# Third layer of a graph network: edge rows put into buckets of source nodes, and summed from there by one-hot products

**Profiler page.** One profiled execution on the slowest core, in us unless ns is written; L12 is line 12 of the kernel. 1 busy time (PEld: TensorE's weight loads), 2 busy tenths in 40 slices (PEclk: granted clock), 3 DMA queues, 4 the chain that ended last, 5 costly groups with the idle time before them and its releaser, 6 DMA issues. The chain is left out here.

```text
span 10791.7 us, 78044 instructions
## 1 busy us (share of the span) xinstructions
PE 4616.2 (43%) x15982; PEld 2932.7 (27%) x15982; DVE 4368.2 (40%) x7068; ACT 2255.1 (21%) x3460; POOL 7715.0 (71%) x6875
## 2 busy tenths in 40 slices
PE   0077777777057777777522222222222222222221
PEld 0033343333023333333312222222222222222221
DVE  3433444444323333343344444444444444444445
ACT  0033343334023333333311001001010010010010
POOL 5666666665666666666557888888888888888884
PEclk9988777878567777777755555555555555555555
DMA  8233333333233333333202333333333333333333
GB/s 300 75 92 93 93 98 92 95 95 92 74 75 90 90 89 91 84 91 87 74 28 43 35 37 37 35 37 37 35 37 35 37 37 35 37 37 35 37 37 72
DMA packets 720256, 736.86 MB, mean 68 GB/s; under 512 B 384442, under 2 KB 472394, under 8 KB 718890
## 3 DMA queue, kind: packets, MB, share of 16 engines
q0 software_dynamic: 398432, 244.82, 19.0%
q1 hardware_dynamic: 312520, 426.93, 12.6%
q10 hardware_dynamic: 9218, 64.36, 1.5%
HBM read 494.10 MB, written 241.38 MB: 68 GB/s over the span
## 5 line engine op out<-in xcount | busy, mean ns | idle before, releaser
L651 POOL DMA_INDIRECT by_src<-arena,put_idx x1568 | 2487.1, 1586 | 483.8 <-issue 472.7
L578 POOL DMA_INDIRECT G<-h_rows,src_idx x1568 | 1555.1, 992 | 757.6 <-issue 462.4
L578 POOL DMA_INDIRECT G<-in_x,src_idx x1470 | 1444.9, 983 | 742.8 <-issue 461.6
L756 PE MATMUL ps_gv<-ident,arena 128*128 128x128 f32 x1568 | 385.8, 427 | 3716.2 <-issue 2698.4
L578 POOL DMA_INDIRECT G<-wh_rows,src_idx x1568 | 1530.9, 976 | 478.2 <-issue 446.1
L756 PEld LDWEIGHTS ps_gv<-ident,arena 128*128 128x128 f32 x1568 | 307.4, 224 | 3778.8 <-issue 2821.9
L1033 DVE TENSOR_TENSOR_SCAN xd_t<-same,xd_t,ps_inj 128x512 f32<-128x512 bf16 x588 | 750.1, 1276 | 839.5 <-remote 606.4
L708 PE MATMUL ps_gv<-attr,w_attr 65*128 65x512 f32 x1568 | 1026.5, 791 | 0.0
L711 PE MATMUL ps_gv<-arena,w_src 128*128 128x512 f32 x1568 | 1009.4, 779 | 0.0
L1175 DVE TENSOR_SCALAR put_idx<-arena,drop 128x8 int32<-128x8 f32 x196 | 45.7, 233 | 2273.6 <-DMA by_src<-arena,put_idx 2273.6
L1056 DVE TENSOR_SCALAR arena<-ps_gv 128x512 f32<-128x512 f32 x392 | 268.2, 684 | 1389.3 <-remote 1023.6
(11 more groups left out here) (162 smaller groups left out, 7055.6 us busy)
## 6 DMA issues: line engine op xcount, KB each, us to landing
inj<-first_edge_rows SPq DMA_DIRECT2D x588, 256.0 KB
running_sums<-arena SPq DMA_DIRECT2D x392, 256.0 KB
same<-same_dst SPq DMA_DIRECT2D x1176, 64.0 KB
first_edge_rows<-zeros ACTq DMA_DIRECT2D x56, 896.0 KB
attr<-in_attr_t SPq DMA_DIRECT2D x392, 128.0 KB
G<-h_rows,src_idx POOLq DMA_INDIRECT x1568
G<-wh_rows,src_idx POOLq DMA_INDIRECT x1568
by_src<-arena,put_idx POOLq DMA_INDIRECT x1568
```

Source lines behind the costliest of these rows:

```text
L578: pool.indirect_dma_start(out_, None, table_in, bass.IndirectOffsetOnAxis(ap=index, axis=0)).then_inc(s, 16)
L651: pool.indirect_dma_start(acc_d[a], bass.IndirectOffsetOnAxis(ap=put_idx[:, g % 2, k:k + 1], axis=0), put[:, g % 2, k * D:(k + 1) * D], No ...
L756: mm = pe.transpose(spread[:, buf % 2, k], src_f[:, buf % 2, k:k + 1].to_broadcast([P, P]), ident[:])
```

**Timings so far.**

- time before, median of 3 runs: 10,782.22 us (10,777.75 to 10,794.33)
- profiled execution: time, span: 10,793.41 us, 10,791.7 us
- busy over the span: PE, DVE, ACT, POOL: 43%, 40%, 21%, 71%
- POOL busy on the third layer's adds (L651): 2,487.1 us, 1,568 of them
- POOL busy on the third layer's gathers (L578, wh_rows): 1,530.9 us, 1,568 of them
- granted TensorE clock, mean: 0.659 of full speed

**Task.**

```python
# layers 1 and 2, each followed by a norm over all nodes and a leaky relu
z = concatenate([x[dst], x[src], attr], axis=-1)
m = sigmoid(z @ Wf + bf) * softplus(z @ Ws + bs)
x = segment_sum(m, dst, num_segments=N) + x
# layer 3, row = src, col = dst
Wh = h @ W + b
Wr, Wc = Wh[row], Wh[col]
dot = sum(Wr * Wc, axis=-1)
sim = dot / maximum(nr * nc, EPS)          # nr, nc: norms of Wr and Wc
base = adj_v * sc * (row != col)           # sc = softplus(c0 * deg_v + c1)
prop_pos = segment_sum((base * relu(sim))[:, None] * Wc, row)
prop_neg = segment_sum((base * -relu(-sim))[:, None] * Wc, row)
return scale * (coeff[0] * prop_pos + coeff[1] * prop_neg + coeff[2] * Wh)
```

**Modification.** In the first layer each edge's bucket (source node modulo 98) is marked in a one-hot tile, and TensorE counts the marks; bucket starts, in units of 512 rows, follow from the counts. In the third layer a placing loop ranks each edge in its bucket (a product with a triangle of ones, carried from tile to tile), and a plain indirect DMA writes a row of 67 numbers (row of the destination, weight, squared norm, source's lane) to its counted place in a table that was zeroed during the first layer. When all are placed, a second loop loads the table in 248 units of 1,024 rows, each half of one bucket: one-hot matrices of the 128 lanes are made, turned, used to pick the sources' rows from an on-chip copy of Wh, and used again to sum the weighted rows, which VectorE adds to the node columns. The gathers, the four tables and their loading at the end are gone. The diff, cut to its core (`mark_buckets` also runs in the first layer's loop, beside `count`):

```diff
+CLASSES = 4
+CB = CLASSES * NT
+RW = D + 3
+WEIGHT_AT, NORM_AT, ROW_AT = D, D + 1, D + 2
+UNIT = 2 * COLS
+NU = 8
+UNITS = -(-(EP // COLS + NT) // (2 * NU)) * NU
+UTRIPS = UNITS // NU
+BROWS = UNITS * UNIT
+ZB = 32 * RW
...
-                def add_run(g, run):
+                def scatter_group(g):
                     h, buf = g // NB, g % NB
-
-                    if run == 0:
-                        wait(s_pidx, done(0, h, buf))
-                        wait(s_put, done(0, h, buf))
-                    for a in range(ACCS):
-                        half = a // (ACCS // 2)
-                        if a % (ACCS // 2) == 0 and (run or g):
-                            wait(s_added[half], added(h, buf, run))
-                        k = run * ACCS + a
+                    wait(s_pidx, done(0, h, buf))
+                    wait(s_norm, done(0, h, buf))
+                    wait(s_put, done(0, h, buf))
+                    for k in range(SLOTS):
                         pool.indirect_dma_start(
-                            acc_d[a], bass.IndirectOffsetOnAxis(ap=put_idx[:, g % 2, k:k + 1], axis=0),
-                            put[:, g % 2, k * D:(k + 1) * D], None, compute_op=ALU.add).then_inc(s_added[half], 16)
+                            bucket_d, bass.IndirectOffsetOnAxis(ap=put_idx[:, buf, k:k + 1], axis=0),
+                            put[:, buf, k], None).then_inc(s_added[buf], 16)
...
+            def measure_rows(h, buf):
+                wait(s_unit[buf], h * 16 + 16)
+                wait(s_outs, udone(h, buf, NB))
+                row_now = rows[buf].rearrange("p a (j f) -> p (a j) f", f=RW)[:, :, ROW_AT]
+                pool.tensor_tensor(onehot[:, buf % NB], across(lane[:], SLOTS), along(row_now, P),
+                                   ALU.subtract).then_inc(s_away, 1)
+
+            pipeline(pool, (measure_rows, 0), n=NU, trips=UTRIPS)
...
+                def count(h, buf):
+                    pe.wait_ge(s_hot, done(0, h, buf))
+                    for k in range(2):
+                        mm = pe.matmul(ps_pos[:, 0:CB], ones_b[:], hot[:, buf % 2, k * CB:(k + 1) * CB],
+                                       start=at_start(h) and buf + k == 0,
+                                       stop=isinstance(h, int) and (h, buf, k) == (TRIPS - 1, NB - 1, 1))
+                    mm.then_inc(s_counted, 1)
...
+            def place(h, buf):
+                def rank(k):
+                    if k or buf or not at_start(h):
+                        if k:
+                            pe.wait_ge(s_reached[0], done(0, h, buf))
+                        else:
+                            pe.wait_ge(s_reached[1], done(0, h, buf, 1))
+                        pe.matmul(ps_rank[k][:, 0:CB], last_row, reached[:, 1 - k], start=True, stop=False)
+                    else:
+                        pe.wait_ge(s_halves, 2)
+                        pe.matmul(ps_rank[k][:, 0:CB], last_row, flat_base, start=True, stop=False)
+                    return pe.matmul(ps_rank[k][:, 0:CB], upto[:], hot[:, buf % 2, k * CB:(k + 1) * CB],
+                                     start=False, stop=True)
+
                 turn_inj(2, h, buf)
-
-                pe.wait_ge(s_srcf, done(0, h, buf))
...
                 mm.then_inc(s_wt, 1)
+                rank(1).then_inc(s_below[1], 1)
...
+            def turn_marks(h, buf):
+                pe.wait_ge(s_onehot, udone(h, buf))
+                pe.wait_ge(s_atc, udone(h, buf, 2))
                 for k in range(SLOTS):
...
+                    mm = pe.transpose(turned_ps[:, buf % 2, k], onehot[:, buf % NB, k], ident[:])
+                mm.then_inc(s_att, 1)
...
+            def pick(h, buf):
+                if buf % NB == 0:
+                    pe.wait_ge(s_halves, 1)
+                    buckets[:] = nc.values_load_multi_w_load_instructions(
+                        bucket_at[0:1, 0, ds(h * (2 * NU) + 2 * buf, 2 * NB)], engines=(mybir.EngineType.PE,),
+                        min_val=0, max_val=(NT - 1) * (D + 1))[1]
+                    pe.wait_ge(s_whn, 1)
+                pe.wait_ge(s_atc, udone(h, buf))
+                pe.wait_ge(s_dotted, udone(h, buf, 1))
+                for a in range(2):
+                    for j in range(TILES):
+                        mm = pe.matmul(ps_two[:, a, j * (D + 1):(j + 1) * (D + 1)], onehot_t[:, buf % 2, a * TILES + j],
+                                       wh_flat[:, ds(buckets[2 * (buf % NB) + a], D + 1)], start=True, stop=True)
+                mm.then_inc(s_wr, 1)
+
+            def sum_unit(h, buf):
+                pe.wait_ge(s_wm, udone(h, buf))
+                pe.wait_ge(s_hadd, udone(h, buf, 2))
+                for a in range(2):
+                    for j in range(TILES):
+                        mm = pe.matmul(summed[buf % 2][:, a], onehot[:, buf % NB, a * TILES + j],
+                                       w_msg[:, buf % 2, a * TILES + j], start=j == 0, stop=j == TILES - 1)
+                mm.then_inc(s_outs, 1)
+
+            for buf in range(2):
+                turn_marks(0, buf)
...
+            pipeline(pe, (turn_marks, -2), (pick, 0), (sum_unit, 1), n=NU, trips=UTRIPS)
...
+                def clear_part(k):
+                    act.dma_start(bucket_parts[:, ds(k * ZB, ZB)], zeros[:, 0:ZB]).then_inc(s_bclr, 16)
...
+            def copy_ranks(h, buf):
+                for k, ranks_now in enumerate((ps_pos, ps_out)):
+                    act.wait_ge(s_below[k], done(0, h, buf))
+                    act.wait_ge(s_ranked[k], done(0, h, buf, 1))
+                    nc.scalar.copy(reached[:, k], ranks_now[:, 0:CB]).then_inc(s_reached[k], 1)
+                    if k == 0:
+                        fill_put(h, buf)
...
+                nc.scalar.copy(put[:, buf, :, 0:D], by_node(ps_g))
+                act.wait_ge(s_norm, done(0, h, buf, 1))
+                nc.scalar.activation(sq, ps_g, ACT.Square).then_inc(s_sq, 1)
+                nc.scalar.copy(put[:, buf, :, WEIGHT_AT], weight[:, cols])
+                nc.scalar.copy(put[:, buf, :, ROW_AT], row_of[:, cols]).then_inc(s_put, 1)
...
+            def make_marks(h, buf):
+                both = onehot[:, buf % NB].rearrange("p k e -> p (k e)")
+                act.wait_ge(s_away, udone(h, buf))
+                steps.then(nc.scalar.activation(both, both, ACT.Abs))
+                nc.scalar.activation(both, both, ACT.Relu, bias=1.0, scale=-1.0).then_inc(s_onehot, 1)
...
+                nc.scalar.copy(onehot_t[:, buf % 2].rearrange("p k e -> p (k e)"),
+                               ps_gv[:, buf % 2].rearrange("p k c -> p (k c)")).then_inc(s_atc, 1)
...
+                nc.scalar.activation(dots[:, 1], dots[:, 1], ACT.Sqrt).then_inc(s_nn, 1)
...
+            def mark_buckets(rnd, h, buf):
+
+                if rnd == 0:
+                    dve.wait_ge(s_counted, done(0, h, buf, 2))
+                at = ds(h * (NB * SLOTS) + buf * SLOTS, SLOTS)
+                v.tensor_tensor(hot[:, buf % 2].rearrange("p (k t) -> p k t", t=NT), across(lane_b[:, 0:NT], SLOTS),
+                                along(bucket[:, at], NT), ALU.is_equal).then_inc(s_hot, 1)
...
+                    mark_buckets(1, i, buf)
                     carry_dst(2, i, buf)
...
+                        dve.wait_ge(s_reached[k], done(0, i, buf))
+                        dve.wait_ge(s_hot, done(1, i, buf))
+                        v.tensor_tensor(ranks[:, k], reached[:, k], hot[:, buf % 2, k * CB:(k + 1) * CB],
+                                        ALU.mult).then_inc(s_ranked[k], 1)
+                        dve.wait_ge(s_ranked[k], done(0, i, buf))
+                        then(v.tensor_reduce(pos[:, k * CLASSES:(k + 1) * CLASSES],
+                                             ranks[:, k].rearrange("p (c t) -> p c t", t=NT), AX.X, ALU.add))
+                    put_free(dve, i, buf)
+                    v.tensor_scalar(put_idx[:, buf], pos, 0.0, None, ALU.add).then_inc(s_pidx, 1)
                     dve.wait_ge(s_sq, done(0, i, buf))
...
+                    v.tensor_reduce(put[:, buf, :, NORM_AT], by_node(sq), AX.X, ALU.add).then_inc(s_norm, 1)
...
+            def weigh(h, buf):
+                now = rows[buf].rearrange("p a (j f) -> p a j f", f=RW)
+                flat = rows[buf].rearrange("p a (j f) -> p (a j) f", f=RW)
+                picked = ps_two[:, :, 0:TILES * (D + 1)].rearrange("p a (j f) -> p a j f", f=D + 1)
+
+                def two_halves(t):
+                    return t.rearrange("p (a j) -> p a j", a=2)
+
+                dve.wait_ge(s_wr, udone(h, buf))
+                dve.wait_ge(s_unit[buf], h * 16 + 16)
+                then(v.tensor_tensor(two_halves(dots[:, 0]), picked[:, :, :, D], now[:, :, :, NORM_AT], ALU.mult))
+                v.tensor_scalar(dots[:, 1], dots[:, 0], SIM_EPS * SIM_EPS, None, ALU.max).then_inc(s_n2, 1)
+                v.tensor_tensor(prod.rearrange("p (a j) f -> p a j f", a=2), picked[:, :, :, 0:D], now[:, :, :, 0:D],
```

(197 more changed lines are left out.)

165 lines of the change are left out of this document (65 added, 100 removed).

**Predicted.** GpSimd was taken to set the pace of the third layer's old loop and of placing. The terms 5,739 + 100 + 2,150 + 1,740 + 130 gave about 9,860 us, range 9,400 to 10,450.

**Outcome.** Slower: a run takes 7.1% more time than it did.

The changed kernel took 11,551.2 us (median of 8 runs, 11,538.1 to 11,567.1) where the kernel before took 10,785.1 us beside it: a ratio of 1.0709, 95% interval 1.0697 to 1.0721. It is 7.1% slower. The profiled execution has a span of 11,572.9 us, against 10,791.7 us before.

The account below looks back on a forecast made before the run.

Parts of the forecast that it names:

- The summing loop: New second loop of the third layer: 248 units of 1,024 rows at 7 us a unit, 1,740 us.
- The way to be slower: Summing loop: hand-offs don't overlap, some 13 us a unit, 3,220 us, ending near 11,340 us; chance of slower 0.06.
- its work, put at 5.5 to 6.5 us: VectorE per summing unit: two 0.69 us passes, one like reduction, small steps and register loads, 5.5 to 6.5 us.
- GpSimd's subtraction: In each unit of the summing loop, guessed at 2 to 3 us.
- ScalarE's passes: In each unit of the summing loop, three passes of 1.06 us.
- TensorE's products: Per summing unit, eight transposes, picks and sums: 2.0 + 2.9 + 2.9 = 7.8 us, less if its clock rises.
- Placing: Third layer's first loop: eight plain scatters a group, GpSimd the limit at 10.8 us a group, about 2,150 us.
- Marks and counts in the first layer: First layer: up to 1 us more in each of 196 groups on VectorE and TensorE, 100 us.

**Why the prediction was wrong.**

The forecast was 9,860 us and a faster kernel; it came to 11,551 us. By its terms:

- **The summing loop (248 units of 1,024 rows) was put at 7 us a unit, 1,740 us; it took 13.3 us a unit, 3,278 us.** This is the step that failed, and the 1,540 us here are nearly the whole miss of 1,691 us. The forecast took the busiest engine's work as the loop's pace, a little less even than its own 7.8 us for TensorE, and put the wait for a buffer's return at nothing. What set it was a ring through three engines: a sum on TensorE gives a one-hot buffer back, GpSimd subtracts into it (1.91 us), ScalarE makes the marks in two passes (2.14 us), and TensorE turns, picks and sums (8.7 us), 13.02 us in all with no overlap, since the turn was placed directly after the sum that it had to wait for. With the turn placed one unit later in TensorE's order and nothing else changed, the kernel took 10,118 us and the loop 1,840 us, 7.45 us a unit: some 1,430 us of the time are this order of work alone, and without it the change was 6.3% faster than the kernel before (10,802 us beside it). With one of ScalarE's two passes of 1.06 us left out instead, 1.03 us came off each unit, as a link of a ring must give.
- **The way to be slower had the right size and the wrong chain.** It named 13 us a unit, for hand-offs from turning to picking to weighing to summing that don't overlap. Those overlapped: TensorE ran its three sets of products back to back, and VectorE weighed beside them; its work, put at 5.5 to 6.5 us, was 3.8 us a unit. The gap stood ahead of the turn. That 11,340 us came near the 11,551 us measured is luck.
- **GpSimd's subtraction was guessed at 2 to 3 us and ScalarE's passes at 1.06 us each; they took 1.91 us and 1.06 us.** These sizes were about right, and were then set aside because neither engine is busy for long; in a ring each counts in full. The Trainium skill, "GPSIMD Engine Reference", section 3.1, has 4,497 ns for a two-input operation over 2,048 elements, so an estimate of 2.25 us for these 1,024; the trace shows 1.91 us.
- **TensorE's products were put at 7.8 us a unit, less if the clock rose; they took 8.7 us in the ring.** Picking and summing were 3.5 us each and not 2.9 us. The 2.9 us came from a mean of 363 ns for one instruction in the kernel before, where the shortest took 274 ns and half of them 421 ns or more; in the ring the mean was 412 to 418 ns, at a granted clock of 0.50, with TensorE waiting 4.4 us in each unit. With the turn moved the wait was gone, the granted clock was 0.70, and the 7 us of the forecast was nearly met at 7.45 us: TensorE worked for 6.6 us of that.
- **Placing was put at 2,150 us and took 2,463 us.** GpSimd's issuing was the larger part of the limit, as forecast: with half the scatters the loop took 1,536 us. The scatters themselves cost what was said (1.00 us and 0.30 us of issue, 10.4 us a group); the 2.2 us beyond that are waits of GpSimd for the next group, 443 us over the loop, for which the forecast had no term; their cause stays open.
- **Marks and counts in the first layer were put at 100 us and cost nothing** that can be seen: the third layer's first scatter starts at 5,735 us, against 5,739 us before.

**What to carry to other kernels.**

For a software pipeline over several engines, write down for each buffer who frees it, who fills it and who takes it next, and count the steps between the free and the take in the order of the engine that does both: with zero steps between, the work of every engine on the way adds up, however idle each of them looks. A deeper look-ahead is not safer when the number of buffers stays: the turn two units ahead with four buffers had no slack, the turn one ahead had a whole unit. An engine's idle time of the same length before the same instruction in every step can be the sign of such a ring; a run that shortens one link, or moves one step, tells whether it is. One index can be worth more than a tuned instruction.

**What the runs showed of the hardware that was not expected.**

TensorE's semaphore updates reached the others late in the placing loop of the change as made, in which GpSimd issues scatters in bursts. Of the 141 recorded updates that say "rows turned", 58 came more than 2 us after the (modelled) end of the last transpose, a tenth of all about 11 us or more; with half the scatters none of 136 did. At 6,909.5 us, for example, such an update is recorded, and ScalarE's copy starts there after a wait of 7.94 us, though the transposes had run from 6,896.0 to 6,897.2 us; GpSimd's last scatter of that burst had ended at 6,908.4 us. In the kernel before, whose GpSimd issues gathers and adds in turn all through the loop, one of the 187 recorded updates after the corresponding transposes was late, so a stream of indirect DMAs alone does not bring it about. What delays them is open; no run took it apart.

VectorE did a two-input operation over 1,024 elements in 1.22 us in the kernel before, and GpSimd one in 1.91 us here: a factor of 1.6.

With the turn moved by one unit, GpSimd's subtraction often fell on VectorE's weighing and held it up (start us, us):

```profile
9005.39 1.96 POOL L718 TENSOR_TENSOR arena<-lane,arena 128x1024 f32<-128x1024 f32 x1 [5.55 <-PE ps_pos L868]
9005.61 1.76 DVE L1385 SCALAR_TENSOR_TENSOR arena<-arena,coef 128x8 f32<-128x8 f32 x1
```

The operation on eight columns ends as the subtraction ends; its median is 0.23 us. Of another small one (L1383) 82 of 248 met a subtraction, with a median of 1.9 us, and the other 166 took 0.17 us. How much of the 7.45 us a unit this costs was not isolated.
